# Fourier convolution on one core: eight channel groups of 96 with two image rows per W unit, in place of four groups of 192 with one row

## The edit

A group becomes one block of 96 channels, so there are eight groups, and a W unit becomes two neighbouring image rows with their two mirrored rows. It is still 384 columns wide, and there are still 256 forward and 256 inverse units and 1032 steps. A group has 32 units, not 64, and a walk 129 steps, not 258. The head has 34 units instead of 66, the tail 32 instead of 64; walks 1 to 6 have both kinds of tiles beside the steps, walk 0 forward tiles alone and walk 7 inverse tiles alone. The fp32r splitting stays in the first and the last walk. The two steps of one loop unit are now two consecutive W frequencies of one block, so that `inverse_h` takes two frequencies of 96 channels where it took one frequency of two blocks. A run of consecutive bytes of `x` and of the output is 384 B (96 channels), where it was 768 B; a row of `s1` and `s2` as the steps read and write it is 768 B, where it was 1536 B; the W units' side of the scratch keeps 1536 B. The scratch has real and imaginary parts interleaved on the partitions, and the DFT tables are permuted to match, so that a unit is stored or loaded with two transfers, not four. In the head all stores of `s1` are issued from SyncE, where ScalarE issued half of them.

```diff
-GROUPS = 4
-GC = CHANNELS // GROUPS
-PAIR = 2 * GC
+GROUPS = NBLOCKS
+ROWS = 2
+GC = BLOCK
+SLAB_ROW = 2 * GC
+PAIR = ROWS * SLAB_ROW
 KX = HALF + 1
-UNITS = GROUPS * KX
-STEPS = 2 * UNITS
+STEPS = GROUPS * KX
+UNITS = STEPS // 2
 QUAD = HALF // 2
-WUNITS = GROUPS * QUAD
+GUNITS = QUAD // ROWS
+WUNITS = GROUPS * GUNITS
-LOOP_FROM, LOOPS = 12, 13
+LOOP_FROM, LOOPS = 12, 5
-BESIDE = QUAD + LEAD
-ALONE = WUNITS - QUAD
-FWD_WHOLE = 2 * QUAD
-INV_SPLIT = 2 * QUAD
+BESIDE = GUNITS + LEAD
+ALONE = WUNITS - GUNITS
+FWD_WHOLE = 2 * GUNITS
+INV_SPLIT = ALONE - GUNITS
...
-        def tile_of(scratch, g, t, q):
-            return scratch[g, t, q, 0:HALF * PAIR].rearrange("(h c) -> h c", h=HALF)
-        def slots_of(scratch, g, t, row):
-            return scratch[g, t].rearrange("(o k) c -> k o c", o=2)[:, :, bass.ts(row, PAIR)]
+        def slab(scratch, g, q):
+            return scratch[g, q][:, 0:HALF * SLAB_ROW].rearrange("t (h c) -> h t c", h=HALF)
+        def slots_of(scratch, g, row):
+            return scratch[g].rearrange("(o k) t c -> (k t) o c", o=2)[:, :, bass.ts(row, PAIR)]
...
         def image(a, k, pair, hh):
-            g = k.first // QUAD
-            row = a[0, HALF * hh:HALF * (hh + 1)][mirrored(k) if pair else local(k)]
-            return row.rearrange("(v w) c -> w v c", v=2)[:, :, g * GC:(g + 1) * GC]
+            g = k.first // GUNITS
+            at = k.count(-1, GUNITS * (g + 2) - 1) if pair else local(k)
+            top = HALF * hh + pair
+            rows = a[0, top:top + HALF - 2 * pair].rearrange("(k r) (v w) c -> k w (r v) c", r=ROWS, v=2)[at]
+            return rows[:, :, g * GC:(g + 1) * GC]
...
-                for t in (1, 0):
-                    sp.dma_start(sin[:, slot, t], tile_of(s1, g, t, 0 if v < 2 else u.count(1, -1 - KX * g))) \
+                for b in range(2):
+                    g, q = place(2 * u.first + b)
+                    if q == 0:
+                        for s in range(2):
+                            sp.wait_ge(s1_put[s], 2 * DMA * GUNITS // 2 * (g + 1))
+                    sp.dma_start(sin[:, slot, b].rearrange("p t e c -> p t (e c)"),
+                                 slab(s1, g, 0 if q < 2 else u.count(2, b - 1 - KX * g))) \
                         .then_inc(sin_in[slot], DMA)
...
-                for t in (1, 0):
-                    part = slice(64 * t, 64 * t + 64)
-                    sp.dma_start(vmov[part, j.slot, 0], slots_of(s2, g, t, local(j))).then_inc(v_in[j.slot], DMA)
-                    if j.first % QUAD:
-                        sp.dma_start(vmov[part, j.slot, 1], slots_of(s2, g, 1 - t, local(j) + QUAD)) \
-                            .then_inc(v_in[j.slot], DMA)
+                for form in (1, 0):
+                    sp.dma_start(vmov[:, j.slot, form], sources[form]).then_inc(v_in[j.slot], DMA)
...
-                    queue.dma_start(slots_of(s1, g, t, local(k)), wout[part, k.slot, :, 0]) \
-                        .then_inc(s1_put[k.slot], DMA)
+            for form in range(2):
+                queue.dma_start(slots_of(s1, g, local(k) + GUNITS * form), wout[:, k.slot, :, form]) \
                     .then_inc(s1_put[k.slot], DMA)
...
-                    c, s = (part.rearrange("p (v e c) -> p v e c", v=2, e=2) for part in source)
-                    nc.gpsimd.tensor_tensor(to[:, 0].rearrange("p v e c -> p (v e c)"), *source, ALU.add)
-                    nc.gpsimd.tensor_tensor(to[:, 1, :, 0], c[:, :, 0], s[:, :, 0], ALU.subtract)
+                    whole = [part.rearrange("p r v e c -> p r v (e c)") for part in (to[:, 0], c, s)]
+                    nc.gpsimd.tensor_tensor(*whole, ALU.add)
+                    nc.gpsimd.tensor_tensor(to[:, 1, ::-1, :, 0], c[:, :, :, 0], s[:, :, :, 0], ALU.subtract)
```

More of the change, by code:

```diff
@@ L98, in __sub__, with place, first_unit, forward_at @@
         return self + -n
[L101 to L109, removed]
-    return None, 0
[L113 to L120, removed]
+def place(n):
+    g = min(n // KX, GROUPS)
+    return g, n - KX * g
+def first_unit(g):
+    return (KX * g + 1) // 2
+def forward_at(n, reg, late=1):
+    g, s = place(n)
+    pos = s + 4 * LEAD - late
+    if g < GROUPS - 1 and LEAD <= pos // 4 < GUNITS + LEAD:
+        return Index(GUNITS * (g + 1) + pos // 4, reg, SPAN // 2), pos % 4
+    return None, 0
+def inverse_at(n, reg, late=1):
+    g, s = place(n)
+    pos = s - 2 * LAG - late
+    if g >= 1 and 0 <= pos < 4 * GUNITS:
+        return Index(GUNITS * (g - 1) + pos // 4, reg, SPAN // 2), pos % 4
+    pos += KX
+    if g >= 2 and pos < 4 * GUNITS:
+        return Index(GUNITS * (g - 2) + pos // 4, reg, SPAN // 2), pos % 4
     return None, 0
@@ L126, in walk, with edges @@
     for g in range(GROUPS):
-        last = KX if g < GROUPS - 1 else (4 * QUAD) // 2 + LAG + 1
-        for u in range(loop_from):
-            unit(g, u, None)
+        start = first_unit(g)
+        end = first_unit(g + 1) if g < GROUPS - 1 else UNITS + LAG
+        for u in range(start, start + loop_from):
+            unit(Index(u))
         with engine.Fori(0, loops) as r:
[L131 to L134, removed]
+            for u in range(start + loop_from, start + loop_from + SPAN):
+                unit(Index(u, r, SPAN))
+        for u in range(start + loop_from + SPAN * loops, end):
+            unit(Index(u))
+def edges(slot, last):
+    return 3 * DMA * sum(place(n)[1] < 2 and n // 2 % 2 == slot for n in range(min(2 * last + 2, STEPS)))
 def walk_w(engine, unit, first, start, end, last):
@@ L175, in spectral_conv @@
         vw = sb("vw", [128, 2, 2, PAIR])
-        vp = sb("vp", [128, 2, 2, 2, GC])
-        yt = sb("yt", [128, 2, 2, 2, 2, GC])
-        sin = sb("sin", [128, SIN_SLOTS, 2, PAIR])
+        vp = sb("vp", [128, 2, ROWS, 2, 2, GC])
+        yt = sb("yt", [128, 2, 2, 2, ROWS, 2, GC])
+        sin = sb("sin", [128, SIN_SLOTS, 2, 2, 2, GC])
         spec_hi = sb("spec_hi", [BLOCK + 1, 2, 2, SIDE], F32R)
@@ L283, in vp_of, with store_s1 @@
         def vp_of(j):
-            return sout[:, :, :, :, :] if j.first >= ALONE and j.slot else vp[:, :, :, :, :]
-        def store_s1(queue, k, halves=(0, 1)):
+            return (sout if j.first >= ALONE and j.slot else vp)[:, :, :, :, :, :]
+        def store_s1(queue, k):
             queue.wait_ge(fwd_out, k.count(4, 4))
-            g = k.first // QUAD
-            for t in halves:
-                part = slice(64 * t, 64 * t + 64)
-                queue.dma_start(slots_of(s1, g, t, local(k)), wout[part, k.slot, :, 0]) \
+            g = k.first // GUNITS
+            for form in range(2):
+                queue.dma_start(slots_of(s1, g, local(k) + GUNITS * form), wout[:, k.slot, :, form]) \
                     .then_inc(s1_put[k.slot], DMA)
-                if k.first % QUAD:
-                    queue.dma_start(slots_of(s1, g, 1 - t, local(k) + QUAD), wout[part, k.slot, :, 1]) \
-                        .then_inc(s1_put[k.slot], DMA)
[L297 to L301, removed]
         def store_y(queue, j):
@@ L306, in store_y, with image_line @@
                 for hh in range(2):
-                    queue.dma_start(image(out, j, pair, hh), yt[:, j.slot, pair, hh]).then_inc(y_put[j.slot], DMA)
-        def image(a, k, pair, hh):
-            g = k.first // QUAD
-            row = a[0, HALF * hh:HALF * (hh + 1)][mirrored(k) if pair else local(k)]
-            return row.rearrange("(v w) c -> w v c", v=2)[:, :, g * GC:(g + 1) * GC]
+                    rows = yt[:, j.slot, pair, hh]
+                    if pair and j.first % GUNITS == 0:
+                        queue.dma_start(image_line(out, j, hh, HALF - 1), rows[:, 0]).then_inc(y_put[j.slot], DMA)
+                        queue.dma_start(image_line(out, j, hh, HALF // 2), rows[:, 1]).then_inc(y_edge, DMA)
+                    else:
+                        queue.dma_start(image(out, j, pair, hh), rows.rearrange("p r v c -> p (r v) c")) \
+                            .then_inc(y_put[j.slot], DMA)
+        def image_line(a, k, hh, row):
+            g = k.first // GUNITS
+            return a[0, HALF * hh + row].rearrange("(v w) c -> w v c", v=2)[:, :, g * GC:(g + 1) * GC]
+        def image(a, k, pair, hh):
+            g = k.first // GUNITS
+            at = k.count(-1, GUNITS * (g + 2) - 1) if pair else local(k)
+            top = HALF * hh + pair
+            rows = a[0, top:top + HALF - 2 * pair].rearrange("(k r) (v w) c -> k w (r v) c", r=ROWS, v=2)[at]
+            return rows[:, :, g * GC:(g + 1) * GC]
         block = ctx.enter_context(nc.Block())
@@ L322, in load_rows @@
                     for hh in range(2):
-                        sp.dma_start(tile[:, k.slot, pair, hh], image(x, k, pair, hh)).then_inc(landed[k.slot], DMA)
+                        rows = tile[:, k.slot, pair, hh]
+                        if pair and k.first % GUNITS == 0:
+                            sp.dma_start(rows[:, 0], image_line(x, k, hh, HALF - 1)).then_inc(landed[k.slot], DMA)
```

(137 more changed lines are left out.)

94 lines of the change are left out of this document (43 added, 51 removed).

## The program it belongs to

```python
# x: (1, 256, 256, 768) f32; nb, bs = 8, 96; w1, w2: (8, 96, 96, 2); b1, b2: (8, 96, 2)
xf = jnp.fft.rfft2(x, axes=(1, 2), norm='ortho').reshape(B, H, W // 2 + 1, nb, bs)
xs = jnp.stack([xf.real, xf.imag], axis=-1)
o1 = jax.nn.relu(compl_mul_add_act(xs, w1, b1))     # complex 96x96 product per channel block
o2 = softshrink(compl_mul_add_act(o1, w2, b2), 0.01)
out = jnp.fft.irfft2(o2[..., 0] + 1j * o2[..., 1], s=(H, W), axes=(1, 2), norm='ortho') + x
```

## Baseline

| | before |
|---|---|
| median of 3 | 6006.56 us (6005.15 to 6008.53) |
| profiled execution | 6007.82 us, its span 6006.0 us |
| TensorE (PE) busy | 5803.1 us, 97% of the span |
| VectorE (DVE) busy | 4353.8 us, 72% |
| ScalarE (ACT) busy | 3215.7 us, 54% |
| GpSimd (POOL) busy | 2970.8 us, 49% |
| chain of work that ended last | PE 92%, issue 2%, DVE 2%, POOL 2% |
| moved by DMA | 1215.09 MB in 1152835 packets |

### One profiled run, no edit

The page is one execution under the profiler, slowest core; times in us unless marked ns, Lnnn a source line. Parts: engine busy times, 40 slices in busy tenths (PEclk is TensorE's granted clock), DMA queues, the critical chain, the costliest instruction groups (busy, mean ns, idle before and its releaser), DMA issues.

```text
span 6006.0 us, 122616 instructions
## 1 busy us (share of the span) xinstructions
PE 5803.1 (97%) x34066; PEld 5051.4 (84%) x34066; DVE 4353.8 (72%) x6988; ACT 3215.7 (54%) x6169; POOL 2970.8 (49%) x2404
## 2 busy tenths in 40 slices
PE   8999999999999999999999999999999999999665
PEld 5579999999988888888888888888899999998322
DVE  7877777777677777777767777777678888887555
ACT  2356666666555555555555555555556666665111
POOL 4444444444366666666566666666322222222555
PEclk9999999999999999999999999999999999999777
DMA  8975555555567777777777677777655555555887
GB/s 271 304 236 171 171 170 168 170 170 171 170 208 228 218 217 217 220 218 219 210 223 220 212 224 218 219 215 221 189 162 172 170 168 168 170 168 163 236 232 213
DMA packets 1152835, 1215.09 MB, mean 202 GB/s; under 512 B 98874, under 2 KB 1152066, under 8 KB 1152580
## 3 DMA queue, kind: packets, MB, share of 16 engines
q1 hardware_dynamic: 1061476, 1134.55, 63.0%
q10 hardware_dynamic: 91104, 77.88, 4.1%
HBM read 608.06 MB, written 603.98 MB: 202 GB/s over the span
## 4 chain that ended last, share of the span: by engine, by line
PE 92%; issue 2%; DVE 2%; POOL 2%; DMA 0%; DVEq 0%; SPq 0%; POOLq 0%; ACT 0%; ACTq 0%
PE h_bank L454 15%; PE l_bank L489 11%; PE l_bank L488 11%; PE l_bank L469 8%; PE l_bank L473 6%; PE l_bank L471 6%; PE inv_bank L561 6%; PE fwd_bank L533 6%; PE ih_odd L501 5%; PE ih_even L501 4%; PE l_bank L475 4%; PE h_bank L526 3%; PE inv_bank L565 2%; PE fwd_bank L530 2%; PE fwd_bank L526 1%
## 5 line engine op out<-in xcount | busy, mean ns | idle before, releaser
L738 POOL TENSOR_TENSOR pf<-hf 128x384 f32<-128x384 f32 x744 | 763.8, 1057 | 1248.9 <-DVE wmov L801 1248.9
L942 POOL TENSOR_TENSOR vp<-vw 128x768 f32<-128x768 f32 x220 | 416.1, 1892 | 1401.2 <-DVE vw L872 1401.2
L652 ACT ACTIVATE above<-l_bank,minus2l 128x384 f32<-128x384 f32 x1032 | 599.0, 580 | 909.0 <-PE l_bank L489 909.0
L454 PE MATMUL h_bank<-fh,sin 128*96 128x128 f32 x8256 | 1071.2, 272 | 3.3 <-DMA sin<-s_scratch 3.3
L454 PEld LDWEIGHTS h_bank<-fh,sin 128*96 128x96 f32 x8256 | 1011.5, 163 | 4.6 <-issue 3.9
L488 PE MATMUL l_bank<-m,hid 97*128 97x192 f32 x4128 | 1008.5, 325 | 0.3 <-DVE shrunk L846 0.3
L489 PE MATMUL l_bank<-m,hid 96*128 96x192 f32 x4128 | 1007.5, 325 | 0.0
L846 DVE SCALAR_TENSOR_TENSOR shrunk<-l_bank,above 128x384 f32<-128x384 f32 x1032 | 570.9, 553 | 577.3 <-ACT above L652 577.1
L852 DVE TENSOR_TENSOR spec_lo<-h_bank,spec_hi 96x512 fp32r<-96x512 f32 x1032 | 709.8, 688 | 283.7 <-ACT spec_hi L659 274.8
L469 PE MATMUL l_bank<-spec_hi,m 96*96 96x512 f32 x2064 | 895.2, 434 | 0.1
L488 PEld LDWEIGHTS l_bank<-m,hid 97*128 97x128 f32 x4128 | 746.3, 189 | 140.0 <-issue 0.6
(11 more groups left out here) (102 smaller groups left out, 10362.6 us busy)
## 6 DMA issues: line engine op xcount, KB each, us to landing
sin<-s_scratch SPq DMA_DIRECT2D x1032, 192.0 KB, 3.1
xt<-in_x SPq DMA_DIRECT2D x1024, 192.0 KB, 3.1
s_scratch<-sout SPq DMA_DIRECT2D x1016, 192.0 KB
vmov<-s_scratch SPq DMA_DIRECT2D x1016, 192.0 KB, 3.5
s_scratch<-wout SPq DMA_DIRECT2D x886, 192.0 KB, 3.1
out_dram<-yt SPq DMA_DIRECT2D x760, 192.0 KB, 3.0
out_dram<-yt ACTq DMA_DIRECT2D x264, 192.0 KB, 2.2
s_scratch<-wout ACTq DMA_DIRECT2D x130, 192.0 KB, 4.1
```

What stands on the lines that cost most here:

```text
L454: mm = nc.tensor.matmul(bank, sin[:, slot, tile, cols], fh[:, e, matrix], start=True, stop=True)
L738: last = vec.tensor_tensor(to[:, form, :, e], hf[:, 0, e], hf[:, 1, e], ALU.add if form == e else ALU.subtract)
```

## A guess before measuring

The prediction took TensorE to bound the head and all walks, but not the tail. Head -165 us, tail -216 us and middle +194 us gave about 5820 us; some 30 us for DMA made it 5850 us, between 5805 and 6020.

## Timing with the edit

Faster: a run takes 2.9% less time than it did.

The changed kernel takes 5831.26 us (median of 4, 5829.62 to 5831.43) against 6005.85 us before: a ratio of 0.9708, 95% interval 0.9691 to 0.9725, so 174.6 us faster. The profiled execution has a span of 5827.8 us.

What follows compares the result with a forecast made beforehand.

Steps and rivals of the forecast that it cites:

- The head: Head: 32 forward units moved out at about 5.15 us each, so the head loses 165 us.
- The tail: Tail: 32 inverse units moved out at about 6.74 us each, so the tail loses 216 us.
- The middle: Walks: 258 steps go from one kind of tile to both, 0.75 us more each, adding 194 us.
- The charge for short runs: Head and tail: some 30 us added for DMA limiting the 66 remaining lone units.
- The strongest way to slower: Middle: short runs cost over 1.43 times the DMA time per step; at 1.5 times about 6250 us; slower had chance 0.21.
- The sum of 187 us: Whole kernel: head and tail savings less the middle's growth, 187 us less, about 5820 us before the DMA charge.

## Looking back

### Why the prediction was nearly right

A unit here is the transform of a few image rows along W, a step the work on one W frequency of one block of channels, and the walks between head and tail are made of steps. The measured cause of the gain is the number of units that run alone. The change took 32 forward units out of the head and 32 inverse units out of the tail and laid them beside steps that run anyway. With only that schedule put back and the new layout kept (groups of 96 channels, shorter runs, two transfers per unit), the kernel took 6016.44 us against 5831.26 us for the change and 6006 us before: the schedule alone is worth 185 us, and everything else in the change costs about 10 us under the old schedule.

Alone, these 64 units took 165.3 + 211.1 = 376.4 us, 5.9 us each; beside the steps they lengthened the walks by 198.2 us, 3.1 us each. The head pays although TensorE is busy throughout both there and in the walks, because a forward unit beside steps asks less of it: alone a unit issues 16 PE instructions in 5.16 us, beside steps two for each of its four tiles, at 0.65 us a tile 2.6 us in all (in this code VectorE then combines the two halves of W first, which a lone unit leaves to TensorE). The tail pays because TensorE waits there, busy 197 of 300 us before the change at a granted clock of 0.76: an inverse unit issues 8 PE instructions in either place, in 6.4 to 6.6 us alone and in 2.6 us beside steps.

- **The head.** The prediction took 32 x 5.15 = 165 us off. Measured up to the first transform along H: 372.8 to 207.5 us, 165.3 us. Right; a head unit took 5.16 us, with TensorE busy throughout.
- **The tail.** It took 32 x 6.74 = 216 us off. Measured after the last transform along H: 474.9 to 263.8 us, 211.1 us. Right within 5 us. The units that run alone went from 420.1 to 205.8 us, 214.3 us less, 6.56 us a unit before, not 6.74. The way from the last transform along H to the first of them grew from 32.2 to 35.3 us, and it is 35.4 us with the old schedule put back in the new layout, so that part belongs to the layout.
- **The middle.** It added 258 steps x 0.75 us = 194 us. Measured from first to last transform along H: 5158.3 to 5356.5 us, 198.2 us. Right within 4 us; steps take 4.62 us with one kind of tile and 5.41 us with both. An estimate from the rows comes to 199 us: the moved units bring 256 tiles of 0.65 us, 166 us, and another 256 tiles, split into three products of together 0.52 us before, are now single products of 0.65 us, 33 us. Twice as many walks brought hardly any waits: TensorE was idle for 0.6 us in all of them together.
- **The charge for short runs.** This is the step that missed. The prediction added some 30 us because the head's DMA share (the mean busy share of the DMA engines) was 0.96 and the tail's 0.84, and so gave 5850 us for a sum of 5820. With runs of 768 B put back in x and in the output the kernel took 5830.96 us, as with 384 B, and head and tail were the same within 1.2 us: the charge was zero. In the head the share was 0.93 with 768 B and 1.00 with 384 B, at 305 GB/s in both. A DMA share near 1 had been read as a limit already reached, but TensorE stayed busy for the whole stretch, and with 192 B runs the same share read 1.09, so 1.00 is no ceiling of this figure. The Trainium skill, "DMA: Bandwidth & Descriptors", section "Specifications", gives 512 B as the least transfer for line rate. The trace agrees in direction, as the same bytes took more DMA share in 384 B runs, but no time was lost by it here, where TensorE set the pace.
- **The strongest way to slower.** It needed the DMA time of a step to grow 1.43 times; by the prediction's own share of 0.73 the middle is full at 1 / 0.73 = 1.37 times. With four transfers per unit kept and all the shorter runs in, the middle's share was 0.78 against 0.72 before the change in the same stretch, 1.08 times. Merging four transfers into two took it back to 0.73, which is why the share before and after reads almost the same. Even with 192 B, at 0.90, the walks took 5358.4 us against 5356.5 us. So the middle had room to spare. What tightened first was the head.
- **What the prediction did not see.** Merged transfers matter in the head, because the change also stopped ScalarE from issuing half of the stores there. With four transfers, all from SyncE, the kernel took 5857.87 us, 25.6 us of the loss in the head, where SyncE issued without waiting for any engine at 6.01 us per unit; with half of the stores handed to ScalarE again it took 5830.61 us. The two parts of the change cancel.

The sum of 187 us stands against 178.2 us between the two spans; what is left is the 5 us of the tail and the 4 us of the walks. That 5850 us came within 19 us of the measured time is partly luck: these 9 us of gain that did not come made up for part of the 30 us charge that was not due.

### What to carry to other kernels

In a staged pipeline whose middle is full of one engine's work, price a lone unit (its whole time in the head or tail) against what it adds when laid beside other work; here halving the groups moved half of the lone units. The prices can be read from the trace before, and the two forms of a unit can differ in work as well as in waiting, so count its instructions in both places. Price the DMA side by what waits, not by its busy share: a share of 1.00 cost nothing in a stretch whose TensorE never idled. When one queue takes over another's transfers, count its issue time per unit against the unit's period.

### What the runs showed of the hardware

The DMA share of the middle, for the same bytes, was 0.69 with runs of 768 B, 0.73 with 384 B and 0.90 with 192 B in x and the output, which are a third of the bytes. The second halving added four times as much as the first (0.17 and 0.04). The Trainium skill, "DMA: Bandwidth & Descriptors", section "How a descriptor splits into AXI transactions", says that a descriptor that starts off a 256 B boundary is fetched from the boundary below it. Counted from the start of the tensor, runs of 384 B start off such a boundary half of the time, runs of 192 B three quarters of the time and runs of 768 B never; the growth agrees in direction, but no run here separates alignment from the count of packets.

In the head a unit's four stores of 64 partitions took SyncE 3.03 us to issue, and its two stores of 128 partitions, with the same bytes, 0.99 us.
